# Delta rule in a two-layer kernel: diagonal blocks in two buffers, another order of the SyncE queue, and the base case ahead of and around the squares on GpSimd

### Which function is being tuned?

```python
def step(S, inp):
    qt, kt, vt, gt, bt = inp
    S = S * jnp.exp(gt)[..., None, None]
    v_old = jnp.einsum('bhk,bhkv->bhv', kt, S)
    delta = (vt - v_old) * bt[..., None]
    S = S + jnp.einsum('bhk,bhv->bhkv', kt, delta)
    ot = jnp.einsum('bhk,bhkv->bhv', qt, S)
    return (S, ot)
...
x = x + _layernorm(_L0_attn_ref(_layernorm(x), ...))   # projections, convolution, silu, delta rule, gate, norm, W_o
x = x + _layernorm(_L0_ffn_ref(_layernorm(x), ...))
x = x + _layernorm(_L1_attn_ref(_layernorm(x), ...))
x = x + _layernorm(_L1_ffn_ref(_layernorm(x), ...))
```

### What does the change do?

The blocks get two buffers, `Db[:, 0]` and `Db[:, 1]`, in turn by chunk. Reading blocks into memory no longer waits until the inverse of this slot is out, only that of the slot before. In SyncE's order, storing the system and reading its blocks back now stand together, behind the store and the reload of the inverse. GpSimd does the first seven steps of the base case ahead of the squares, and the other seven between the squares and the norms; it fills the diagonal and transposes where it did before, behind the weights. The wait for `x_out` moves from the start of the base case to its end.

```diff
-        Db = sb("Db", [P // BLK * U, BLK, BLK])
+        Db = sb("Db", [P // BLK * U, 2, BLK, BLK])
...
-                def blocks_from_memory(s):
+                def blocks_from_memory(s, c):
                     sp.wait_ge(am_out.sem, am_out.after(s))
                     settled()
-                    sp.wait_ge(x_out.sem, x_out.after(s))
-                    sp.dma_start(Db[:], blocks(A_am)).then_inc(am_in.sem, 16)
-
-                def inverse_to_memory(s):
+                    sp.wait_ge(x_out.sem, x_out.before(s))
+                    sp.dma_start(Db[:, (c + 1) % 2], blocks(A_am)).then_inc(am_in.sem, 16)
+
+                def inverse_to_memory(s, c):
                     sp.wait_ge(base_done.sem, base_done.step(s, 1))
                     settled()
                     sp.wait_ge(x_in.sem, x_in.before(s))
-                    sp.dma_start(blocks(A_x), Db[:]).then_inc(x_out.sem, 16)
+                    sp.dma_start(blocks(A_x), Db[:, c % 2]).then_inc(x_out.sem, 16)
...
                         s = q * NC + c
+                        inverse_to_memory(s, c)
+                        inverse_from_memory(s, c)
                         if more or c < NC - 1:
                             am_to_memory(s, c)
-                        inverse_to_memory(s)
-                        inverse_from_memory(s, c)
-                        if more or c < NC - 1:
-                            blocks_from_memory(s)
+                            blocks_from_memory(s, c)
...
-                def base_case(s, first, last):
-
+                def base_case(s, c, first, last):
+
+                    D = Db[:, c % 2]
                     if first == 1:
                         pool.wait_ge(am_in.sem, am_in.before(s))
-                        pool.wait_ge(x_out.sem, x_out.before(s))
...
+                def base_out(s, c):
+                    D = Db[:, c % 2]
                     pool.wait_ge(base_steps.sem, base_steps.after(s))
+                    pool.wait_ge(x_out.sem, x_out.before(s))
                     settled()
...
                             stage_back(s)
                             stage_front(s)
+                            base_case(s, c, 1, BLK // 2)
                             squares(s, c)
-                            base_case(s, 1, BLK // 2)
+                            base_case(s, c, BLK // 2, BLK - 1)
                             norms(s)
                             keep_rq(s, c)
                             out_factors(s, c)
                             weights(s, c)
-                            base_case(s, BLK // 2, BLK - 1)
-                            base_out(s)
+                            base_out(s, c)
                             unit_diagonal(s, c)
```

More of the change, by code:

```diff
@@ L715, in _ @@
                 am_to_memory(-1, -1)
-                blocks_from_memory(-1)
+                blocks_from_memory(-1, -1)
                 with rounds(sp, HP // 2 - 1) as qq:
@@ L761, in base_case @@
                             pool.wait_ge(base_steps.sem, base_steps.step(s, 2 * (k - 1)))
-                        nc.gpsimd.tensor_tensor(prod, Db[:, 0:k, k:k + 1].broadcast_to([P // BLK * U, k, n]),
-                                                Db[:, k:k + 1, k + 1:].broadcast_to([P // BLK * U, k, n]),
+                        nc.gpsimd.tensor_tensor(prod, D[:, 0:k, k:k + 1].broadcast_to([P // BLK * U, k, n]),
+                                                D[:, k:k + 1, k + 1:].broadcast_to([P // BLK * U, k, n]),
                                                 ALU.mult).then_inc(base_steps.sem, 1)
                         pool.wait_ge(base_steps.sem, base_steps.step(s, 2 * k - 1))
-                        nc.gpsimd.tensor_tensor(Db[:, 0:k, k + 1:], Db[:, 0:k, k + 1:], prod, ALU.add).then_inc(base_steps.sem, 1)
-                def base_out(s):
+                        nc.gpsimd.tensor_tensor(D[:, 0:k, k + 1:], D[:, 0:k, k + 1:], prod, ALU.add).then_inc(base_steps.sem, 1)
+                def base_out(s, c):
+                    D = Db[:, c % 2]
                     pool.wait_ge(base_steps.sem, base_steps.after(s))
+                    pool.wait_ge(x_out.sem, x_out.before(s))
                     settled()
-                    nc.gpsimd.memset(Db[:].rearrange("p i j -> p (i j)")[:, 0:BLK * BLK:BLK + 1], 1.0).then_inc(base_done.sem, 1)
+                    nc.gpsimd.memset(D.rearrange("p i j -> p (i j)")[:, 0:BLK * BLK:BLK + 1], 1.0).then_inc(base_done.sem, 1)
                     pool.wait_ge(base_done.sem, base_done.step(s, 1))
                     settled()
-                    nc.gpsimd.tensor_copy(Dt[:], Db[:].rearrange("p i j -> p j i")).then_inc(base_done.sem, 1)
+                    nc.gpsimd.tensor_copy(Dt[:], D.rearrange("p i j -> p j i")).then_inc(base_done.sem, 1)
                 def unit_diagonal(s, c):
```

### Where does the old version spend its time?

How to read it: one execution, slowest core, us unless ns; L and a number is a source line. 1 busy time by engine, 2 the same in 40 slices (tenths; PEclk the granted TensorE clock), 3 DMA queues, 4 the chain that set the end, 5 groups by cost and what they waited for, 6 DMA issues and landing times. The chain is left out here.

```text
span 2760.7 us, 67058 instructions
## 1 busy us (share of the span) xinstructions
PE 2515.2 (91%) x21859; PEld 1791.6 (65%) x21859; DVE 1726.3 (63%) x4084; ACT 1468.3 (53%) x4198; POOL 1042.5 (38%) x3038
## 2 busy tenths in 40 slices
PE   5999999999999999999999859995888886999998
PEld 4787878888888788888788725552333333565554
DVE  5676777777777677777777535544677765454442
ACT  2677777777777777777777511110555551111111
POOL 3466666666666566666666411101000000010000
PEclk9999999999999999999999979996899998999999
DMA  2121211211212112112111030001133214232322
GB/s 72 33 53 44 52 48 42 54 48 45 54 43 52 48 41 52 48 47 52 43 41 41 24 115 1 1 0 30 33 56 54 47 28 113 44 46 29 57 44 40
DMA packets 296076, 125.39 MB, mean 45 GB/s; under 512 B 121168, under 2 KB 290640, under 8 KB 295728
## 3 DMA queue, kind: packets, MB, share of 16 engines
q1 hardware_dynamic: 295728, 121.05, 20.3%
HBM read 80.29 MB, written 23.72 MB: 38 GB/s over the span
## 5 line engine op out<-in xcount | busy, mean ns | idle before, releaser
L1016 DVE SCALAR_TENSOR_TENSOR dr_conv<-PS,dr_cw,dr_conv 128x256 f32<-128x256 f32 x1185 | 571.6, 483 | 94.0 <-ACT dr_conv L860 63.0
L1154 PE MATMUL PS<-Xc,dr_Wp 128*128 128x262 f32 x1584 | 446.9, 405 | 10.8 <-PEq L645 6.4
L1154 PEld LDWEIGHTS PS<-Xc,dr_Wp 128*128 128x128 f32 x1584 | 273.8, 193 | 49.1 <-issue 10.4
L762 POOL TENSOR_TENSOR dr_Dm<-dr_Db 32x14 f32<-32x14 f32 (+6 forms) x896 | 231.5, 258 | 139.0 <-DMA dr_Db<-dr_am 78.9
L766 POOL TENSOR_TENSOR dr_Db<-dr_Db,dr_Dm 32x14 f32<-32x14 f32 (+6 forms) x896 | 237.4, 265 | 71.0 <-POOL dr_Dm L762 0.3
L192 POOL TENSOR_TENSOR n_rstd<-n_rstd,half 128x4 f32<-128x4 f32 x16 | 16.9, 1056 | 647.1 <-DVE n_rstd L148 647.1
L860 ACT ACTIVATE dr_conv<-PS,dr_cw 128x256 f32<-128x256 f32 x395 | 189.3, 479 | 127.8 <-PE PS L1154 127.7
L2010 ACT ACTIVATE at_PT<-PS 128x512 f32<-128x512 f32 (+3 forms) x384 | 170.5, 490 | 123.7 <-PE PS L1927 101.5
L2029 DVE TENSOR_REDUCE at_mx<-PS 128x1 f32<-128x128 f32 (+7 forms) x256 | 181.1, 752 | 85.7 <-PE PS L1900 84.0
L2277 PE MATMUL PS<-XT,ex_W 128*128 128x512 f32 x512 | 230.8, 593 | 0.0
L2335 ACT ACTIVATE do_sg<-PS 128x512 f32<-128x512 f32 x80 | 47.8, 597 | 318.3 <-PE PS L2277 318.3
(11 more groups left out here) (263 smaller groups left out, 5756.3 us busy)
## 6 DMA issues: line engine op xcount, KB each, us to landing
dr_am<-dr_AM SPq DMA_DIRECT2D x64, 256.0 KB, 2.3
dr_Tm<-dr_t SPq DMA_DIRECT2D x64, 256.0 KB, 2.9
dr_Xm<-dr_x SPq DMA_DIRECT2D x64, 256.0 KB, 3.4
do_cwB<-do_cw_rows SPq DMA_DIRECT2D x64, 256.0 KB, 8.5
dr_Wp<-in_L_W_qkv SPq DMA_DIRECT2D x96, 64.0 KB, 1.9
at_qs<-at_QP SPq DMA_DIRECT2D x96, 64.0 KB
at_ks<-at_QP SPq DMA_DIRECT2D x96, 64.0 KB
ex_W<-in_w SPq DMA_DIRECT2D x16, 256.0 KB, 5.4
```

Source lines behind the costliest of these rows:

```text
L762: nc.gpsimd.tensor_tensor(prod, Db[:, 0:k, k:k + 1].broadcast_to([P // BLK * U, k, n]), Db[:, k:k + 1, k + 1:].broadcast_to([P // BLK * U, ...
L1016: ins = nc.vector.scalar_tensor_tensor(out, src[:, :, j:j + P], cw[:, w, hh, kind, j:j + 1], out, ALU.mult, ALU.add)
L1154: last = nc.tensor.matmul(bank[i % 2][:, 0:B * CW].rearrange("p (b n) -> p b n", b=B), Wp[:, w, k, kind, hh, :], Xc[:, (c + 2) % NC, k, :, ...
```

### How long did it take before?

| what | value |
|---|---|
| time, median of 3 | 2750.77 us (2748.88 to 2757.2) |
| profiled execution | 2762.57 us, span 2760.7 us |
| PE busy | 2515.2 us, 91% |
| DVE, ACT, POOL busy | 1726.3, 1468.3, 1042.5 us |
| 200 to 1600 us (60 of the 64 slots) | PE 1343.75 us busy, POOL 852.55, granted clock 0.99 |
| in that stretch: POOL L750 (squares) waited for ACT L866 | 237.4 us in 59 waits |
| in that stretch: POOL L762 (base case) waited for the blocks | 75.5 us in 57 waits |
| in that stretch: SyncE waited for the landing of `dr_t` | 120.6 us in 60 waits |

### What was predicted before the run?

It took the GpSimd and SyncE loop, about as long as TensorE's busy time, as the bound: 3.5 + 0.3 + 1.1 - 0.9 = 4.0, less 0.5 slack, so 3.5 us a slot, some 220 us over 63 slots: 2,970 us (2,870 to 3,050).

### What happened to the run time?

Change in run time: +6.6%.

The kernel after takes 2935.59 us (median of 4 runs, 2932.65 to 2937.24), against 2753.98 us for the kernel before: 1.0659 times as long, 95% interval 1.0636 to 1.0683, or 182 us more. The span of the profiled execution is 2930.8 us, against 2760.7 us before. The extra time lies in the delta rule.

A forecast was written before the change was run, and what follows sets the result against it.

The forecast's parts named there:

- The store's trip goes onto the loop: SyncE's queue: the next system's store, now behind the inverse's store and reload, adds 3.5 us a slot, plus 0.3 for waits.
- The request lands sooner: SyncE's queue: the request for the blocks no longer queues close behind the two reloads, giving back about 0.9 us a slot.
- The squares move into the loop: GpSimd: the squares, 1.04 us, formerly done in the idle 3.89 us before the blocks land, join the loop; counted as 1.1.
- The late squares delay the norms, and the other engines wait for them: Delta rule: later squares on GpSimd delay the norms, so TensorE, VectorE and ScalarE wait; no separate size given.
- Slack: Loop of GpSimd and SyncE: about 0.5 us a slot of slack, taken off the added 4.0 us.
- Two buffers free nothing: Blocks' buffers: a second buffer gains nothing, since base case and request still alternate; no size given.
- The way to the other side: GpSimd: base case starts in the former 3.89 us idle, handing over some 4 us earlier; about 2,700 us; faster 0.06.

### Why was the prediction right in its direction and its mechanism, and where its sizes were off?

**The main cause.** GpSimd's base case and SyncE's transfers form one loop with a lap in each of the 64 slots, and the change puts the store of the next system to device memory on it: SyncE issues it only behind the store and the reload of this slot's inverse, and the blocks for the next base case can be read back only when it has landed. From that store to the request for the blocks it is 3.72 us a slot, of which before nothing was on the loop: the store was issued 6.6 us ahead of the request and landed after 2.3 us. With the store and the request moved ahead of the inverse's transfers, and all else as in the changed kernel, the time went from 2935.59 to 2791.71 us. The opposite test agrees: SyncE's new order alone, with GpSimd's old one, took 2912.34 us against some 2,752 us before. SyncE's order is not the only one that lengthens the loop, though. With the store of the system alone put back to its old place, and GpSimd's new order kept, the kernel took 2961.59 us: by another way, told below, GpSimd's new order costs as much.

The forecast was 2,970 us (2,870 to 3,050); measured were 2,936 us. The total came nearer than its terms by luck: what the quicker transfers give back was put too small and in part not at all, a slack that was not there was taken off, and the two partly cancel.

**The store's trip goes onto the loop (forecast 3.5 us and 0.3 for waits).** It measured 3.72 us. Its time to landing went from a median of 2.3 us, when it ran alone beside the base case, to 3.4 us behind the two reloads of 256 KB each.

**The request lands sooner (forecast 0.9 us back).** It was 1.31 us: from the request to the start of the base case, 3.34 us became 2.03 us. Before, it was issued right behind the two reloads of 256 KB; now it is issued when the system's store has landed. Two transfers of 32 KB on the loop, the inverse's transposed store and the request, in the DMA issues from 200 to 1500 us of the kernel after (KB each, median us to landing):

```profile
dr_t<-dr_Dt SPq DMA_DIRECT2D x51, 32.0 KB, 1.7
dr_Db<-dr_am SPq DMA_DIRECT2D x51, 32.0 KB, 1.9
```

and in those from 200 to 1600 us of the kernel before:

```profile
dr_Db<-dr_am SPq DMA_DIRECT2D x59, 32.0 KB, 3.1
...
dr_t<-dr_Dt SPq DMA_DIRECT2D x59, 32.0 KB, 2.5
```

**A term that the forecast lacked.** The inverse's own store also lands sooner: 0.57 us a slot, and a median of 1.7 us in place of 2.5 for `dr_t`. It is not that the system's store no longer runs beside it. With SyncE's new order and GpSimd's old one the system's store comes later too, and from 200 to 1500 us of that run the row is

```profile
dr_t<-dr_Dt SPq DMA_DIRECT2D x52, 32.0 KB, 2.5
```

The gain goes with GpSimd's new order (1.7 to 2.1 us in the runs that have it with the whole projection, 2.4 to 2.5 in those with the old one); why stays open.

**The squares move into the loop (forecast 1.1 us).** GpSimd's part of the lap grew by 0.90 us. With SyncE's order already new, GpSimd's new order cost only 23 us in all.

**The late squares delay the norms, and the other engines wait for them.** The norms do come later, 10.7 us behind the start of the base case in place of 5.0 (means of 58 and 59 laps), but the squares are only 1.04 us of that; most of it is the second half of the base case, which the forecast did not name. The waits did grow: from 200 to 1500 us, VectorE waited 91.7 us for the product of the norms (`dr_nk`), before 41.7 us. With SyncE's new order and GpSimd's old one it waited 109.5 us, though, so they come with the longer loop and not with the late squares.

**Slack (forecast 0.5 us, taken off).** There was none to see: the measured terms, 3.72 + 0.90 - 1.31 - 0.57 - 0.03, give 2.71 us, and that is what the lap grew by, from 22.97 to 25.68 us. The forecast's 23.3 us for the old lap came from a count over 1,400 us and was 0.3 us high. So the forecast sum of 3.5 us a slot was 0.8 us too large: the two landings that became quicker made nearly 1 us of it and the store and the squares 0.3 us, against 0.5 us of slack that was wrongly taken off.

**TensorE.** The forecast took it for nearly as long as the loop and no more. With half of the q, k and v projection left out the changed kernel took 2940.58 us, the same, at a granted clock of 0.88 in the delta rule; the kernel before with the same cut took 2797.85 us and was not faster either. So TensorE's work sets neither kernel. That the loop set the kernel before as well is shown by the run with both requests ahead of the inverse's transfers and GpSimd's old order: with all of TensorE's work its slot is 22.45 us in place of 22.97. In the changed kernel TensorE was granted a mean clock of 0.93 from 200 to 1500 us, before 0.99, and it was busy 1200.31 of these 1,300 us, before 1260.17.

**Two buffers free nothing.** That holds in the order in which the change uses them, because the request stands behind a wait for the inverse's store and that wait alone already frees a single buffer. The buffers pay in another order: with both requests (the store of the system and the read of its blocks) ahead of the inverse's transfers, and GpSimd's old order, the kernel takes 2727.3 us, 0.9905 times the time before (0.9883 to 0.9927).

**The way to the other side.** It was that the base case would start in the 3.9 us in which GpSimd used to wait ahead of the squares. It never did: the blocks came too late by 8.15 us a slot (472.5 us in 58 waits, 200 to 1700 us).

**What the forecast did not see.** The second half of the base case used to run on GpSimd while VectorE made the next system and SyncE stored it. Rows of the kernel before, VectorE and SyncE's queue:

```profile
815.05 1.65 DVE L1079 SCALAR_TENSOR_TENSOR dr_AM<-PS,dr_negc,dr_Ex 128x256 f32<-128x256 f32 x4
```

```profile
816.80 0.36 SPq L668 DMA_DIRECT2D dr_am<-dr_AM  x1
818.40 0.32 SPq L680 DMA_DIRECT2D dr_x<-dr_Db  x1
```

The system was stored at 816.80, while the base case had until 818.19. In GpSimd's new order the inverse comes before the system: 846.16 against 847.26 in one slot of the changed kernel, where VectorE ends the system's last piece, and by 2.0 us on the mean of 58 laps. Before the change the system was 1.9 us ahead.

```profile
845.61 1.65 DVE L1080 SCALAR_TENSOR_TENSOR dr_AM<-PS,dr_negc,dr_Ex 128x256 f32<-128x256 f32 x4
```

That is why putting only the system's store back to the head of the queue did not help: it took 2961.59 us, the slowest of all, for the inverse's store then waits, 2.9 us longer than in the changed kernel, behind a system that isn't made. It is also why GpSimd's order still costs 64 us (2791.71 against 2727.3 us) when the requests are early: making, storing and reading the system then follow each other with GpSimd idle. The two old orders fit each other; each new one alone cost 161 us (SyncE's) and 210 us (GpSimd's), both together 182.

The Trainium skill, DMA: Bandwidth & Descriptors, section "Two DMAs through the same engine are not ordered", says that a transfer which reads what an earlier one wrote must be issued only after that one's completion semaphore. By it the store's landing can't be overlapped with the request, in any order. The kernel has that wait in every order that was tried: 3.72 us lie between the two issues in the changed kernel, and 2.44 us with both requests ahead of the inverse's transfers. What would happen without the wait no run here shows.

### What carries over to other kernels?

When two engines and an in-order issue queue form a loop, write down the lap part by part, and for each transfer that is moved ask which waits now stand ahead of it in that queue; a second buffer pays only if the request that fills it stands ahead of the waits that belong to the first. Look also at what used to run beside the moved work: work pulled forward into an idle gap may have been hiding something else. Price a transfer by what stands just ahead of it in the queue: the 32 KB read of the blocks took 3.1 us behind two reloads of 256 KB and 1.9 us without them.

### What did the runs show of the hardware that was not expected?

Taking matmuls away made the kernel before slower, by 45 us, while the mean granted clock fell. 200 to 1500 us of the kernel before, and then of the run with half of the projection left out:

```profile
200.00:1500.00 1300.00, 1260.17 (x14899) 1052.19 (x14902) 935.29 (x2434) 986.25 (x3056) 811.87 (x2537) 0.99 0.19 47
```

```profile
200.00:1500.00 1300.00, 1175.30 (x13837) 938.40 (x13837) 917.81 (x2376) 953.06 (x2978) 790.37 (x2488) 0.94 0.19 46
```

Of the 0.58 us by which the lap grew, 0.18 us are on GpSimd, 0.23 us on the landing of the inverse's store and 0.13 us on that of the blocks. The median time to landing of the `dr_t` store was 2.9 us in place of 2.5. Whether the lower clock or a shifted meeting of the transfers did it was not tried.

In the kernel after, the granted clock can be seen to be lower for a stretch behind a wait of TensorE. Its timeline:

```profile
809.55 1.75 PE L1205 MATMUL PS<-ones,dr_Qsq 128*128 128x1 f32 x8 [1.76 <-POOL dr_Qsq L749]
811.17 2.09 PE L1155 MATMUL PS<-Xc,dr_Wp 128*128 128x262 f32 x4
...
837.19 1.13 PE L1155 MATMUL PS<-Xc,dr_Wp 128*128 128x262 f32 x4
```

The same four matmuls take 2.09 us there and 1.13 us in the next slot. The granted clock of these two stretches, in the column ahead of the DMA share:

```profile
811.17:813.26 2.09, 2.09 (x9) 1.22 (x13) 0.83 (x3) 0.00 (x0) 1.70 (x6) 0.50 0.00 0
837.19:838.32 1.13, 1.13 (x13) 0.73 (x16) 1.13 (x5) 0.35 (x3) 0.84 (x3) 1.00 0.00 0
```

That is 1.2 GHz and 2.4 GHz. TensorE was idle from 807.8 to 809.5 us, still at a granted clock of 1.00; from 809.5 to 810.5, when it worked again, the mean was 0.61, then 0.50 up to 819, and 1.00 from 820 us on. The Trainium skill, TensorE: Matmul & The Clock Gate, section "HAM oscillation — how this bites in real kernels", tells of a kernel whose clock goes back and forth between the two levels as TensorE waits. This trace agrees, with a mean of 0.93 in place of 0.99. What the lower clock costs the changed kernel was not tried by itself; with half of the projection left out as well, a mean of 0.88 left its time as it was (2940.58 us).
